# The last mixture of experts: one list per expert for both batches, results stored to their homes by number

## What was changed

1. **One list for both batches.** Each expert has 4096 rows of one DRAM buffer to itself, so a row's position is its expert's start plus its rank, and the second batch's ranks go on where the first's end. The slots are now 8192/256 + 7 = 39. Since at least nine slots are full with the first batch alone, whatever the data, those come first (`first_slots`), and the other 30 once the second batch is scattered (`other_slots`). SP reads from a table both a slot's expert and where its rows are.
2. **A row carries its number and its gate.** Scattered rows have 131 numbers instead of 128: the row's home in the results, its gate, and the gate times the factor that gives x back from the normalised row. There are two copies of the normalised tiles, one for each choice; ScalarE makes the second (`twin`).
3. **Results go home by number.** VectorE adds the second bias (`result`), ScalarE scales by the gate (`gated`), VectorE adds the gated x and takes the homes (`finish`), and GpSimd stores the 256 result rows by two indirect DMAs. Rows that no token fills go to a spare region. The mixing then reads whole blocks in order (`load_results`, 512 KB each), adds the two halves, and ScalarE normalises (`normalise`). The first batch's four blocks are mixed from item 30 on, the others behind the last item.
4. **Loads in the attention.** Weights, biases and tables are loaded, and the buffer is cleared, beside the attention. The matmuls for the biases and the scaling of the first weights stand at the front of the mixture.

The rings for rows and results have 13 places; weights keep four. The diff, cut to its core:

```diff
+RW = D + 3
+CAP = BATCH * SEQ
+BLOCKS = NE * CAP // RS
+FIRST = (GT * P * 2 - NE * (RS - 1) + RS - 1) // RS
+EARLY = GT * P * 2 // RS + NE - 1
+ITEMS = TILES * P * 2 // RS + NE - 1
+LATE = ITEMS - FIRST
+WW = 2 * FF + 8
 WRING = 4
-ZRING = 4
-ROW_AT = 3
-ROUTE = 69
-
-
-def ffn_layer1(nc, dr, X, g, out):
+XRING = 13
+XLEAD = 4
+TRASH = ITEMS * RS
+CHOICE = 41
+ARR = 12
+TAB_A = 19
+TAB_B = 22
+MIX_AT = 30
+FSTEPS = 2 * BPT + 1
...
+    def zero(self, nc):
+        nc.gpsimd.memset(self.blank[:, :], 0.0).then_inc(self.blanked, 1)
+
+    def load(self, sp, dr):
+        for dst, src in ((self.wt[:, :, 0:FF], "d_w1"), (self.wt[:, :, FF:2 * FF], "d_w2"), (self.wt[:, :, 2 * FF + FC:WW], "d_b2"),
+                         (self.b1raw[:, :, :], "d_b1"), (self.rr[:, :], "d_wr"), (self.rbias[:, :], "d_rbias"),
+                         (self.lng[:, :], "d_lng"), (self.lnb[:, :], "d_lnb"), (self.tri[:, :], "d_tri"), (self.ones[:, :], "d_ones"),
+                         (self.table[:, :], "d_table"), (self.ids[:, :, :], "d_ids")):
+            sp.dma_start(dst, dr[src]).then_inc(self.loaded, 16)
+        sp.wait_ge(self.blanked, 1)
+        sp.dma_start(dr["d_xs"].rearrange("(p r c) d -> p r (c d)", p=P, c=2),
+                     self.blank[:, None, :].to_broadcast([P, (BLOCKS + 1) * RS // (2 * P), 2 * RW])).then_inc(self.cleared, 16)
+        sp.wait_ge(self.loaded, 16 * 12)
+        sp.wait_ge(self.cleared, 16)
...
+            @block.sync
+            def _(sp):
+                W.load(sp, dr)
+
```

SP's queue:

```diff
-                def load(j):
-                    h, i = divmod(j, NS)
+                def weights(j):
                     if j >= WRING:
-                        sp.wait_ge(down_mm, j - WRING + 1)
...
-                    if i == 0:
-                        sp.wait_ge(sent[h], 16 * 2 * GT)
-                    if j >= WRING:
-                        sp.wait_ge(xt_mm, j - WRING + 1)
-                    sp.dma_start(xs[:, j % WRING, :, :],
-                                 dr[f"d_xs{h}"][i * RS:(i + 1) * RS, :].rearrange("(s p) d -> p s d", p=P)).then_inc(xs_in[j % WRING], 16)
-
-                def keep(j):
-                    h, i = divmod(j, NS)
-                    sp.wait_ge(ys_done, j + 1)
-                    sp.dma_start(dr[f"d_ys{h}"][i * RS:(i + 1) * RS, :].rearrange("(s p) d -> p s d", p=P),
-                                 ys[:, j % WRING, :, :]).then_inc(ys_out[j % WRING], 16)
+                        sp.wait_ge(yt_done, j - WRING + 1)
...
+                    sp.dma_start(wslot[:, j % WRING, None, :], wt[:, bass.ds(expert, 1), :]).then_inc(ws_in[j % WRING], 16)
...
+                def rows(j):
+                    if j >= XRING:
+                        sp.wait_ge(returned[j % XRING], 32 * (j // XRING))
...
+                    sp.dma_start(xs[:, j % XRING, :, :].rearrange("p s d -> p (s d)"),
+                                 dr["d_xs"].rearrange("(r s) d -> r (s d)", s=2)[bass.ds(row, P), :]).then_inc(xs_in[j % XRING], 16)
...
+                def load_results(n):
+                    sp.dma_start(z[:, n % GRP, :, :],
...
+                def all_returned(slots):
+                    for q in range(XRING):
+                        sp.wait_ge(returned[q], 32 * len(range(q, slots, XRING)))
...
                 sp.wait_ge(scaled_w, NE)
-                for j in range(ITEMS):
-                    if j % NS == 0:
-                        sp.wait_ge(route, (j // NS) * ROUTE + ROUTE)
-                    load(j)
-                    if j >= WRING:
-                        keep(j - WRING)
-                for j in range(ITEMS - WRING, ITEMS):
-                    keep(j)
-                for n in range(NBLK):
+                sp.wait_ge(b_done, 1)
+                sp.wait_ge(tab_a, TAB_A)
+                for j in range(WRING):
+                    weights(j)
+                sp.wait_ge(sent[0], 16 * 2 * GT)
+                for j in range(FIRST):
+                    rows(j)
+                for j in range(WRING, ITEMS):
+                    if j == FIRST:
+                        sp.wait_ge(tab_b, TAB_B)
+                    weights(j)
+                    if j == FIRST:
+                        sp.wait_ge(sent[1], 16 * 2 * GT)
+                        for i in range(FIRST, FIRST + XLEAD):
+                            rows(i)
+                    if j >= FIRST and j + XLEAD < ITEMS:
+                        rows(j + XLEAD)
+                    if j == MIX_AT + 1:
+                        all_returned(EARLY)
+                        for n in range(GRP):
+                            load_results(n)
+                for n in range(GRP):
+                    store(n)
+                all_returned(ITEMS)
+                for n in range(GRP, NBLK):
+                    load_results(n)
+                for n in range(GRP, NBLK):
                     store(n)
                 sp.wait_ge(stored, 16 * NBLK)
```

ScalarE's and GpSimd's parts:

```diff
+                act.wait_ge(b_mm, 1)
+                for e in range(NE):
+                    nc.scalar.activation(wt[:, e, 0:FF], wt[:, e, 0:FF], ACT.Copy, scale=lng[:, e:e + 1]).then_inc(scaled_w, 1)
...
+                    act.wait_ge(inv_step, 3 * h + 3)
+                    for t in range(GT):
+                        tile = h * GT + t
+                        nc.scalar.activation(xr[:, 1, tile, 0:D], X[:, tile, :], ACT.Identity, bias=nbias[:, tile:tile + 1],
+                                             scale=S.rr[:, tile:tile + 1]).then_inc(twin, 1)
...
+                def gated(j):
+                    act.wait_ge(yb_mm, j + 1)
...
-                    nc.scalar.activation(yT[:, j % 2, :], db[:, j % 2, :], ACT.Identity, bias=b2s[:, h, i:i + 1]).then_inc(yt_done, 1)
+                        act.wait_ge(ys_done, j - 1)
+                    for s in range(2):
...
+                            if k > 0:
+                                pool.wait_ge(twin, tile + 1)
+                            nc.gpsimd.indirect_dma_start(dr["d_xs"], bass.IndirectOffsetOnAxis(ap=posu[:, h, k, t:t + 1], axis=0),
+                                                         xr[:, k, tile, :], None).then_inc(sent[h], 16)
...
-                def fetch(tile):
...
-                for h in range(BATCH):
-                    for q in range(WRING):
-                        pool.wait_ge(ys_out[q], 16 * len(range(q, (h + 1) * NS, WRING)))
-                    for t in range(GT):
-                        fetch(h * GT + t)
-                        if t % BPT == 1 and t > 1:
-                            power((h * GT + t) // BPT - 1)
-                    power((h + 1) * GRP - 1)
+                for j in range(ITEMS):
+                    pool.wait_ge(ys_done, j + 1)
+                    for s in range(2):
+                        nc.gpsimd.indirect_dma_start(dr["d_ret"],
+                                                     bass.IndirectOffsetOnAxis(ap=home[:, j, s:s + 1], axis=0),
+                                                     ys[:, j % XRING, s, :], None).then_inc(returned[j % XRING], 16)
+                    if j >= MIX_AT - 2 and (j - MIX_AT) % 2 == 0 and (j - MIX_AT + 2) // 2 < GRP:
+                        power((j - MIX_AT + 2) // 2)
```

VectorE's and TensorE's:

```diff
+                router_weights()
                 stats(0)
                 stats(1)
-                router_weights()
+                expert_bias()
+                numbers()
                 norm(0)
                 scales(0)
                 stats(2)
-                dve.wait_ge(c_in, 16 * 6)
                 low(0)
                 stats(3)
                 logits(0)
                 choose(0)
+                arrange(0)
                 norm(1)
-                arrange(0)
                 scales(1)
+                first_slots()
                 low(1)
-                hidden_bias()
-                tables(0)
                 logits(1)
                 choose(1)
                 arrange(1)
-                tables(1)
-
...
+                def result(j):
+                    dve.wait_ge(down_mm, j + 1)
...
+                    nc.vector.tensor_scalar(yT[:, j % 2, :], db[:, j % 2, :],
+                                            wslot[:, j % WRING, 2 * FF + FC:2 * FF + FC + 1], None, ALU.add).then_inc(yt_done, 1)
...
+                def finish(j):
+                    nc.vector.tensor_tensor(home[:, j, :], xs[:, j % XRING, :, D], table[:, T_SPARE][:, 2 * j:2 * j + 2], ALU.max)
+                    dve.wait_ge(yg_done, 2 * j + 2)
+                    if j >= XRING:
+                        dve.wait_ge(returned[j % XRING], 32 * (j // XRING))
+                    for s in range(2):
+                        last = nc.vector.scalar_tensor_tensor(ys[:, j % XRING, s, :], xs[:, j % XRING, s, 0:D],
+                                                              xs[:, j % XRING, s, D + 2:D + 3], yg[:, j % 2, s, :], ALU.mult, ALU.add)
+                    last.then_inc(ys_done, 1)
+
+                def mix(n):
+                    w = n % 2
+                    dve.wait_ge(z_in[n % GRP], 16 * (n // GRP + 1))
```

(34 more changed lines are left out.)

539 lines of the change are left out of this document (300 added, 239 removed).

## The program it belongs to

```python
logits = x @ router_W + router_b
w, idx = jax.lax.top_k(logits, K)                      # K = 2
w = jax.nn.softmax(w, axis=-1)
xhat = (x - mu) * jax.lax.rsqrt(var + EPS)
h = xhat[:, :, None, :] * ln_g + ln_b                  # per expert
a = jax.nn.gelu(einsum('bseh,ehf->bsef', h, W1) + b1)  # 128 -> 512
y = einsum('bsef,efh->bseh', a, W2) + b2               # 512 -> 128
out = sum over the two chosen experts of gate * (y + x)
```

## Where the time went without the edit

| What | us |
|---|---|
| runs: median (lowest, highest) | 2306.9 (2305.41, 2310.82) |
| the profiled execution / its span | 2308.45 / 2306.5 |
| PE, DVE, ACT, POOL busy in the span | 1831.2, 1520.0, 988.1, 891.3 |

### Its profile

The page is one execution under the profiler, slowest core; times in us unless marked ns, Lnnn a source line. Parts: engine busy times, 40 slices in busy tenths (PEclk is TensorE's granted clock), DMA queues, the critical chain, the costliest instruction groups (busy, mean ns, idle before and its releaser), DMA issues. The chain is left out here.

```text
span 2306.5 us, 40390 instructions
## 1 busy us (share of the span) xinstructions
PE 1831.2 (79%) x14736; PEld 1397.8 (61%) x14736; DVE 1520.0 (66%) x3565; ACT 988.1 (43%) x2118; POOL 891.3 (39%) x605
## 2 busy tenths in 40 slices
PE   3888888887499998999975998479977996488870
PEld 2676777776256664566644766367856884477760
DVE  5777787775687773877736787867776777600234
ACT  2555555454135555355553544222322332355540
POOL 4555565554225553255541555300011002550326
PEclk9999999998589998799997999789998998599995
DMA  4111111110100000000000322100000004265542
GB/s 165 74 57 64 66 74 74 56 65 29 38 1 1 1 1 1 1 1 1 1 1 20 106 91 79 44 1 1 1 2 1 1 1 138 91 205 168 185 148 60
DMA packets 87303, 122.33 MB, mean 53 GB/s; under 512 B 12928, under 2 KB 52480, under 8 KB 86464
## 3 DMA queue, kind: packets, MB, share of 16 engines
q1 hardware_dynamic: 83008, 111.32, 14.3%
q0 software_dynamic: 4096, 8.40, 1.2%
HBM read 43.53 MB, written 18.48 MB: 27 GB/s over the span
## 5 line engine op out<-in xcount | busy, mean ns | idle before, releaser
L1047 POOL TENSOR_TENSOR mb_psum<-mb_pt 128x1024 f32<-128x1024 f32 x112 | 267.0, 2387 | 314.9 <-ACT mb_pt L1027 314.1
L1027 ACT ACTIVATE mb_pt<-mb_stb 128x1024 f32<-128x1024 f32 x256 | 249.1, 1020 | 148.0 <-PE mb_stb L1128 147.5
L915 DVE TENSOR_REDUCE mb_mxp<-mb_p1b 128x1 f32<-128x512 f32 x352 | 231.5, 685 | 67.1 <-PE mb_p1b L1112 62.9
L351 DVE TENSOR_TENSOR ma_tr<-ma_pbank,ma_cs 128x512 f32<-128x512 f32 x256 | 161.7, 685 | 94.0 <-PE ma_pbank L66 81.9
L2089 ACT ACTIVATE mc_p<-mc_sb,mc_nb 128x512 f32<-128x512 f32 (+3 forms) x160 | 97.9, 621 | 187.8 <-DVE mc_nb L1977 187.8
L488 ACT ACTIVATE ma_e<-ma_sbank,ma_mx 128x80 f32<-128x80 f32 x512 | 120.4, 385 | 98.2 <-DVE ma_mx L358 98.2
L2167 PE MATMUL mc_pv<-mc_v,mc_pt 128*128 128x128 f32 x1088 | 150.1, 282 | 10.9 <-DVE mc_pt L2026 10.6
L1112 PE MATMUL mb_p1b<-mb_ks,mb_qs 96*128 96x512 f32 x352 | 153.0, 480 | 6.1 <-DVE mb_qs L908 2.8
L1642 POOL TENSOR_TENSOR mc_frs<-mc_fve,mc_half 128x4 f32<-128x4 f32 x8 | 8.1, 1009 | 375.0 <-DVE mc_fve L1626 375.0
L439 POOL TENSOR_TENSOR ma_qt<-ma_tr,ma_swp 128x512 f32<-128x512 f32 x64 | 83.2, 1304 | 171.8 <-DMA ma_swp<-ma_tr 171.5
L2167 PEld LDWEIGHTS mc_pv<-mc_v,mc_pt 128*128 128x128 f32 x1088 | 134.1, 192 | 22.3 <-DVE mc_pt L2026 18.2
(11 more groups left out here) (371 smaller groups left out, 4883.2 us busy)
## 6 DMA issues: line engine op xcount, KB each, us to landing
ma_swp<-ma_tr SPq DMA_DIRECT2D x256, 128.0 KB, 2.0
md_wslot<-md_wt SPq DMA_DIRECT2D x46, 512.0 KB, 3.3
mb_gb<-b_gates SPq DMA_DIRECT2D x64, 256.0 KB, 3.3
d_xs<-md_blank SPq DMA_DIRECT2D x2, 2944.0 KB, 19.7
md_xs<-d_xs SPq DMA_DIRECT2D x46, 128.0 KB, 3.1
d_ys<-md_ys SPq DMA_DIRECT2D x46, 128.0 KB, 1.8
mg_X<-x SPq DMA_DIRECT2D x4, 512.0 KB, 9.5
ma_cs<-cs SPq DMA_DIRECT2D x1, 2048.0 KB, 10.1
```

What stands on the lines that cost most here:

```text
L351: nc.vector.tensor_tensor(tr[:, G % TRS, part, :, :], pbank[:, i % 2, :].rearrange("p (c t) -> p c t", c=2), cs[:, b // 2, part, None, :]. ...
L915: nc.vector.tensor_reduce(mxp[:, r // NCH, r % NCH:r % NCH + 1], pass_bank(r), AXX, ALU.max).then_inc(p1_max, 1)
L1027: nc.scalar.activation(pt[:, T % RING, :, :].rearrange("p (b h) q -> p b (h q)", b=2), stb[:, 2 * (i % 2):2 * (i % 2) + 2, :], ACT.Exp, sc ...
L1047: nc.gpsimd.tensor_tensor(psum[:, n % SUMS, :, :], pt[:, T % RING, :, :], pt[:, (T + 1) % RING, :, :], ALU.add).then_inc(summed, 1)
```

## Timing with the edit

The edit saved 3.3% of the run time.

The changed kernel takes 2230.8 us (median of 8 runs, 2226.63 to 2232.46), the kernel before 2306.16 on the same chips (8 runs, 2299.55 to 2310.82): ratio 0.9671, 95% interval 0.9657 to 0.9686. The forecast was 2227 in a range of 2208 to 2262. The profiled execution took 2226.76 us, span 2225.0.

What follows compares the result with a forecast made beforehand. Items were taken as paced by loads queued behind result stores (4.76 us against 4.0), then a 62.5 us tail without matmuls. Tenth item 2061.0 + 2 + 128 + tail 36.1 gave span end 2227.1; against the median 2227, range 2208 to 2262.

Steps and rivals of the forecast that it cites:

- clock behind the wait: At the tenth item, after TensorE waits for the second batch's rows: 2 us for its clock to return from the lower level.
- tail: From the last down projection to the span's end: 36.1 us, bounds 31 to 45, against 64.7 before.
- bias matmuls: Mixture's front: 64 small matmuls at clock 0.50 take 13.5 us; VectorE's wait before the first norm ends 4.4 us later.
- Rival 2: Mixture's front: the bias matmuls run at full clock, so the start is 7 us earlier: 2220 us; chance 0.10.
- 32 rounds: From the tenth item's transpose to the last down projection: 32 rounds at 4.0 us each, 128.0 us.
- rival 1: Items: SP's register reads, weight-copy waits, result loads or VectorE's waiting keep 4.76 us an item, 24 more: 2251; chance 0.15.
- signs of being wrong: TensorE waiting for weights or VectorE for result loads among items; stores over 2 us; bias matmuls under 8; tail over 45.
- rival 3: GpSimd's scatters: rows of 131 numbers cost 0.24 us more each, 15 us in all: 2242; chance 0.06.
- rival 4: VectorE and GpSimd hinder each other: scatters give 22 us more, a pair of stores takes 3.2: 2249; chance 0.04.
- Rival 5: First nine items' table or weights come late, so all 39 start behind the second batch: 2261; chance 0.04.
- Rival 6: GpSimd's two stores an item set the pace, the bound from 2.0 us each; 2317 at 3.4; chance 0.03.
- moved loads: Loads and buffer clearing moved beside the attention: 21.5 MB more there, costed at 0, bounds 0 to +2 us.

Runs made afterwards that it cites:

- e3: Changed kernel with the 64 bias matmuls moved behind the first batch's counts, bias sum and weight scaling also later: 2226.5 us, ratio 0.9624 to the kernel before.
- e2: Changed kernel with XLEAD 0 instead of 4, an item's rows loaded right behind its own weights: 2248.51 us, ratio 0.9726 to the kernel before.
- e5: Changed kernel with XLEAD 1, the rows of item j+1 loaded behind the weights of item j: 2226.46 us, one execution; mixture 293.6 us.
- e9: Changed kernel with later bias matmuls, 60 filler transposes before the tenth item, four mixing blocks in flight, result loads one an item, MIX_AT 28: 2215.73 us.
- e7: Changed kernel with four blocks in flight in the mixing instead of two, normalised in place: 2229.19 us, one execution; tail 35.3 us.
- e1: Changed kernel with SP waiting for both batches' scatters before loading the first nine items' rows: 2262.04 us, ratio 0.9785 to the kernel before.
- e10: Changed kernel with three stores an item instead of two, the extra one to a buffer nobody reads: 2243.31 us, one execution; mixture 303.4 us.
- e4: Changed kernel with the twelve loads of weights, biases and tables issued and awaited at the mixture's start, not in the attention: 2242.85 us, ratio 0.9715.
- e6: Changed kernel with 60 transposes of overwritten result ahead of the tenth item's transpose: 2227.55 us, one execution; mixture 290.2 us.

## Looking back

### Why the prediction was right, and where its steps were off

The mixture was forecast to take 2227.1 - 1937.1 = 290.0 us and took 290.4. That 0.4 us is luck: three steps were off by 1.2, 3.5 and 2.6 us, and they cancel. What was not luck is the mechanism, which the experiments bear out.

| step | forecast | measured |
|---|---|---|
| start to the first norm | 14.3 | 14.1 |
| start to the first scatter | 38.8 | 39.7 |
| start to the tenth transpose | 123.9 | 125.1 |
| wait of TensorE there | 6.2 | 8.28 |
| clock behind the wait | 2 | 2.5 |
| tenth transpose to the last down projection's end | 130 | 126.5 |
| tail | 36.1 | 38.7 |

- *The bias matmuls* held: 13.78 us at 0.50 against 13.5, the first norm 4.2 us later in the mixture than before against 4.4, and e3 puts the price of their place at 6.5. In the steps from there to the first scatter 1.1 us were missed. Rival 2 (full clock) is out.
- *The items.* The mechanism held (e2, e5). The pace was sized a little too high, 3.89 for 4.0, and "32 rounds" was too many: 29 intervals lead to the last transpose, and from there it is 9.5 us to the end and not 12. Against that stand 1.7 us of the wait at item 31. This was rival 1's place, with the cause that it named (2 MB of results in front of the weights), and a wait of TensorE for the weights among the items was one of the signs of being wrong that the prediction gave. It came, but as one interval and not a pace: 1.7 us, not 24.
- *The tail* missed by 2.6, and the step that failed is the time from the last down projection to the last store. I had 4.0 us to the start of that store; it took 7.1 (2186.26 to 2193.40). The results of the last four items are ready at 2183.77, 2185.84, 2188.75 and 2189.96, 6.2 us from first to last where three pairs of stores take 7.6, so the eight last stores run back to back from 2184.06 and the last item's wait for the others'. I first took the mixing's powers in GpSimd's queue for the cause; e9 has them earlier, and there it is still 6.8 (2184.43 to 2191.26). Behind the start of that store 1.3 came back: the first sum stands 6.7 us behind it, and my terms for the landings and SP's waits came to 8.0. The four blocks took 12.3 us (2200.10 to the last sum's statistics at 2212.38) against 12.0, but not as I argued: VectorE's own work is 2.04 a block, and two waits for ScalarE of 1.79 and 1.18, with an apply between them, fill it up; e7 took 3.3 us of this away.
- *Odd rows* (rival 3) cost nothing: 958 ns as before. *VectorE and GpSimd* (rival 4): scatters of 958 ns median and 1235 at most, stores of 958 and 1232; nothing like a blocked product of 353 each time. The Trainium skill (SBUF — State Buffer, "SBUF: two separate sides") says that GpSimd can't write descriptors while VectorE holds the port that both share; in this run that would show at most in the few longest ones, 0.28 us over the median. Rival 5 is out, and e1 gives what its loss would have cost, 31 against the 34 that I had. Rival 6: a store takes 1.26 us with its gap. Its condition, a bound only from 2.0 us a store, left out the backlog: in e10 the queue takes 3.89 us an item, less than twice 2.0, and the last store comes 17 us later.
- *The moved loads*, costed at nothing: SP's wait at the end of its attention block was 380.8 us, so nobody waited for them; e4 shows them on the path when they stand at the mixture's start.
- *Not separated.* No run takes back the shorter list or the stores to their homes. Seven items fewer at 3.89 us would be 27 of the 55 us of the items, an estimate. The tail's 26 us are the whole exchange of gathers for stores and block loads, of which only the mixing's buffers (e7) were tested.

The median of the runs, 2230.8, lies 4 us above the profiled execution, and the executions differ by 6. Two places that vary are seen in the profiles of all versions: the start of the mixture (14 us apart) and the interval at item 31 (1.7 to 6.0 over 3.89). The runs behind that median have no profile, so that these account for the 4 us is not shown.

### What to carry to other kernels

Read a loop's price from one iteration that waited for nothing beside the mean: 3.99 and 4.76 told here what running ahead would give, and one item of lead was enough to get it. A queue that starts with a backlog needs its room over the whole loop and not per item, and large loads put in front of a small one that the next item needs cost a wait even where two items of time seem to cover it. A sum that comes out to 0.4 us can hold three steps that are off by 1 to 4; only the stages' own times show it.

### What the runs showed of the hardware that was not expected

- With 8.28 us idle ahead of the tenth item TensorE's clock fell within the wait and stood at 0.50 as the item began (the change). In e9, with 1.98 us idle, it fell after the wait and not in it: 1.00 as the tenth item began and 0.59 from 2061 to 2064. With 1.67 us idle it stayed at 1.00 (e6). Each is one execution. During the 60 transposes whose result nobody reads it stayed at 1.00.
- 64 matmuls of one column ran 13.78 us at 0.50, the lower level, from first to last, with TensorE busy all the time.
- 16,899 KB of zeros written from one small tile landed in 72.1 us (the page's columns of 222 and 219 GB/s), and the mixture behind that attention started no later than before, as far as its spread of 14 us tells.
- Two small loads with many short pieces kept SP for 3.79 and 3.54 us each, several times the 0.7 of a 2 MB load (two took 1.32).
